# A recommendation tower on one core: the third quarter of the batch also goes by parts, with turns in a bank of their own and a new order

## The diff under test

Quarter 2 goes by parts as quarter 3 does: eight parts in place of four, two whole quarters in place of three. The whole products, sums and moves of quarter 2 go (link, top1, top2, the lane moves). The turns write to the bank pV, the permuted pairs share pZ with the cross products. The layer norm's gl is multiplied into a copy of the first layer's weights once, so the copy of a turned part needs one instruction in place of three. The second layer's bias is put into the accumulator by four products, so VectorE finishes a part with one instruction in place of two. Nearly all lists have a new order; most of the products that only filled gaps (idle_products) are gone from the middle.

```diff
+WHOLE = 2
+TAILS = PARTS * (QUARTERS - WHOLE)
...
-        pX = bank("pX")
+        pV = bank("pV")
...
-            return pX[:, 0:BLOCK * PERM * PG].rearrange("k (b t g) -> k b t g", t=PERM, g=PG)[:, :, lo:hi, :]
+            return pZ[:, 512 - BLOCK * PERM * PG:512].rearrange("k (b t g) -> k b t g", t=PERM, g=PG)[:, :, lo:hi, :]
...
+        def parts_before(n):
+
+            return max(0, PARTS * (UNITS[n].q - WHOLE) + UNITS[n].at // SIZE)
...
             def stage_z(n):
                 after(pe, cross_chosen, n)
+                after(pe, pairs_ready, parts_before(n))
...
             def turn_u(r):
                 pe.wait_ge(u_copied, r + 1)
-                pe.wait_ge(pW_free, QUARTERS + r)
+                after(pe, h1T_ready, r)
                 for cols in COLUMN_GROUPS:
-                    mm = pe.matmul(pW[cols, 0:P], u_sb[:, cols], eye_sb[:, :], start=True, stop=True)
+                    mm = pe.matmul(pV[cols, 0:P], u_sb[:, cols], eye_sb[:, :], start=True, stop=True)
                 mm.then_inc(u_turned, 1)
 
             def top1_part(r):
                 pe.wait_ge(uT_ready, r + 1)
+                if r == 0:
+                    pe.wait_ge(pW_free, WHOLE + 1)
+                    pe.wait_ge(top_in, TOP_LOADS)
+                    pe.wait_ge(w1_ready, KZ)
+                after(pe, h2_dotted, r)
...
             def turn_h1(r):
                 pe.wait_ge(h1_added, r + 1)
                 for cols in COLUMN_GROUPS:
-                    mm = pe.matmul(pW[cols, 2 * P:3 * P], h1_part[:, cols], eye_sb[:, :], start=True, stop=True)
+                    mm = pe.matmul(pV[cols, 2 * P:3 * P], h1_part[:, cols], eye_sb[:, :], start=True, stop=True)
                 mm.then_inc(h1_turned, 1)
+                width = H2 // PARTS
+                for j in range(PARTS):
+                    pe.matmul(pW[PB * j:PB * (j + 1), 3 * P:3 * P + width], ones[:, 0:PB],
+                              b2_rows[:, width * j:width * (j + 1)], start=True, stop=False, skip_group_check=True)
...
             stage_t(31)
-            top1(2, 0, 1)
-            stage_u(31)
-            top1(2, 1, 2)
-            top1(2, 2, 3)
-            top1(2, 3, 4)
+            top1_part(2)
+            link_part(3)
+            turn_h1(2)
+            permute(12)
             stage_p(14)
             stage_z(13)
-            link_part(0)
-            top2(2)
+            turn_u(3)
+            sum_u(3)
+            top2_part(2)
+            stage_u(31)
             stage_m(15)
             permute(13)
...
+            top1_part(3)
+            link_part(4)
+            turn_h1(3)
+            stage_m(16)
...
             sum_y()
...
+            def scale_w1(k):
+                act.wait_ge(top_in, TOP_LOADS)
+                act.wait_ge(bl_in, BL_LOADS)
+                act.activation(w1_scaled[:, k, :], w1_sb[:, k, :], ACT.Copy, scale=gl_sb[:, k:k + 1]).then_inc(w1_ready, 1)
...
             def place_u(r):
...
-                for k in range(KZ):
-                    a = act.activation(uT[:, k, :], pW[:, PB * k:PB * (k + 1)], ACT.Copy, scale=gl_sb[:, k:k + 1])
-                a.then_inc(uT_ready, 1)
+                act.activation(uT[:, :, :], pV[:, 0:KZ * PB].rearrange("p (k b) -> p k b", k=KZ), ACT.Copy).then_inc(uT_ready, 1)
...
             def dot_part(r):
                 dve.wait_ge(part_top2, r + 1)
-                dve.tensor_tensor(h2_part[:, 0, :], pW[:, 3 * P:3 * P + H2 // PARTS], b2_part[:, :],
-                                  ALU.add).then_inc(pW_free, 1)
-                dve.wait_ge(pW_free, QUARTERS + r + 1)
-                dve.scalar_tensor_tensor(h2_part[:, 1, :], h2_part[:, 0, :], 0.0, w3_part[:, :], ALU.max, ALU.mult,
+                dve.scalar_tensor_tensor(h2_part[:, :], pW[:, 3 * P:3 * P + H2 // PARTS], 0.0, w3_part[:, :], ALU.max, ALU.mult,
                                          accum_out=y_part[:, r:r + 1]).then_inc(h2_dotted, 1)
```

More of the change, by code:

```diff
@@ L117, in tower @@
 def tower(nc, tables, ids, bases, eye, ws, wsi, owner, gs, bs, dense, wd, gd, bd, wl, wlx, upper, gpq, bpq, fold,
-          foldx, xscale, w1, b1, w2, b2, w3, gl, bl, bl_cols, b1_parts, b2_parts, w3_parts, same, out):
+          foldx, xscale, w1, b1, w2, b2, w3, gl, bl, bl_cols, b1_parts, b2_rows_in, w3_parts, same, out):
     f32, i32 = mybir.dt.float32, mybir.dt.int32
@@ L565, in permute @@
                 pe.wait_ge(cross_chosen, crossed_by(part))
-                after(pe, pairs_ready, r)
+                after(pe, pairs_ready, part - PARTS * WHOLE)
                 pe.wait_ge(sx_ready, 1)
@@ L714, in _ @@
             idle_products(0, 1)
+            first_dense(1)
             stage_t(2)
-            first_dense(1)
+            stage_m(0)
+            first_dense(2)
             stage_u(2)
-            stage_m(0)
+            first_dense(3)
             stage_t(3)
-            first_dense(2)
             stage_u(3)
             stage_p(0)
-            first_dense(3)
+            dense_parts(0)
             stage_t(4)
-            dense_parts(0)
+            dense_parts(1)
             stage_u(4)
-            dense_parts(1)
             dense_parts(2)
+            stage_t(5)
+            stage_u(5)
             dense_parts(3)
-            stage_t(5)
             stage_m(1)
+            stage_t(6)
+            stage_p(1)
+            stage_u(6)
+            dense_parts(4)
+            stage_t(7)
+            dense_parts(5)
+            stage_u(7)
+            stage_z(0)
+            dense_parts(6)
+            dense_parts(7)
+            stage_t(8)
+            stage_m(2)
+            stage_u(8)
+            stage_p(2)
             prepare_link(0, 1)
-            stage_u(5)
-            stage_p(1)
+            stage_z(1)
             prepare_link(1, 2)
-            stage_t(6)
+            stage_t(9)
+            stage_m(3)
+            stage_u(9)
+            stage_p(3)
+            stage_t(10)
             prepare_link(2, 3)
+            stage_u(10)
             prepare_link(3, 4)
[L744 to L768, removed]
             stage_t(11)
@@ L813, in _ @@
             top1(0, 2, 3)
+            top1(0, 3, 4)
             stage_t(18)
-            top1(0, 3, 4)
+            stage_z(6)
             stage_u(18)
-            stage_z(6)
+            top2(0)
+            stage_z(7)
             stage_t(19)
             stage_m(8)
-            stage_z(7)
             stage_u(19)
             stage_p(8)
-            top2(0)
             stage_t(20)
-            idle_products(9, 1)
+            link(1, -1, 0)
             stage_u(20)
-            stage_m(9)
@@ L831, in _ @@
-            link(1, -1, 0)
+            link(1, 0, 1)
             stage_t(21)
-            stage_p(9)
-            link(1, 0, 1)
-            stage_u(21)
             link(1, 1, 2)
             link(1, 2, 3)
+            stage_m(9)
+            stage_u(21)
+            link(1, 3, 4)
             stage_t(22)
-            link(1, 3, 4)
+            stage_z(8)
             stage_u(22)
+            stage_p(9)
+            stage_t(23)
             stage_m(10)
-            stage_t(23)
-            stage_z(8)
@@ L847, in _ @@
             stage_u(23)
+            transpose_z(1)
+            permute(8)
             stage_p(10)
-            transpose_z(1)
-            stage_z(9)
+            top1(1, 0, 1)
+            top1(1, 1, 2)
+            top1(1, 2, 3)
             stage_t(24)
+            top1(1, 3, 4)
             stage_m(11)
             stage_u(24)
+            link_part(0)
+            stage_z(9)
+            stage_t(25)
             stage_p(11)
-            top1(1, 0, 1)
-            top1(1, 1, 2)
-            stage_t(25)
@@ L860, in _ @@
-            top1(1, 2, 3)
+            permute(9)
+            turn_u(0)
             stage_u(25)
+            top2(1)
+            stage_t(26)
+            sum_u(0)
             stage_z(10)
-            top1(1, 3, 4)
-            stage_t(26)
+            top1_part(0)
+            stage_u(26)
             stage_m(12)
-            stage_u(26)
-            stage_z(11)
[L869 to L884, removed]
+            stage_t(27)
+            link_part(1)
+            turn_h1(0)
+            stage_u(27)
+            stage_p(12)
+            sum_u(1)
+            permute(10)
+            turn_u(1)
+            stage_t(28)
+            top2_part(0)
+            stage_u(28)
+            stage_m(13)
+            stage_t(29)
@@ L885, in _ @@
+            stage_z(11)
+            link_part(2)
+            top1_part(1)
+            permute(11)
             stage_u(29)
+            stage_p(13)
+            turn_h1(1)
             stage_z(12)
-            stage_p(13)
+            turn_u(2)
             stage_t(30)
-            transpose_z(2)
-            permute(12)
+            top2_part(1)
+            sum_u(2)
             stage_u(30)
@@ L1039, in move_lower_lanes @@
                     if lane == 0:
-                        act.activation(rows[:, LANE_Q], kept[:, 0], ACT.Copy)
+                        act.activation(rows[:, EXTRA], kept[:, 0], ACT.Copy)
```

(244 more changed lines are left out.)

483 lines of the change are left out of this document (234 added, 249 removed).

## What the kernel has to compute

```python
x = layer_norm(dense_t @ Wd.T, gd, bd)
y = layer_norm(jnp.einsum('bnd,ed->bne', sparse_t, Ws), gs, bs)
y = jnp.einsum('bne,pn->bep', y, Wsi)
y = layer_norm(y, gsi, bsi)
y = jnp.swapaxes(y, 1, 2)
T = jnp.concatenate([x[:, None, :], y], axis=1)          # 33 vectors of 128
Z = jnp.einsum('bnd,bmd->bnm', T, T)
Zflat = Z[:, TRIL_I, TRIL_J]                              # 528 products
out = layer_norm(Zflat @ Wl.T, gl, bl)                    # 512, the first 384 used
...
h = jnp.concatenate([z, r_dense_t], axis=1)
h = jnp.maximum(h @ W_top1 + b_top1, 0.0)                 # 640 -> 512
h = jnp.maximum(h @ W_top2 + b_top2, 0.0)                 # 512 -> 256
y = h @ W_top3
```

## Baseline

| | before |
|---|---|
| median of 3 runs | 179.43 us |
| the profiled execution's own time | 178.06 us |
| its span | 176.2 us |
| TensorE busy | 152.9 us (87%) |
| VectorE busy | 131.2 us (74%) |
| ScalarE busy | 111.2 us (63%) |
| GpSimd (gathers) busy | 102.9 us (58%), over after slice 32 of 40 |
| chain that ended last | TensorE 62%, ScalarE 13%, VectorE 8%, issue 8%, GpSimd 4%, DMA 3% |

### Profiler output for the unedited kernel

The page is one execution under the profiler, slowest core; times in us unless marked ns, Lnnn a source line. Parts: engine busy times, 40 slices in busy tenths (PEclk is TensorE's granted clock), DMA queues, the critical chain, the costliest instruction groups (busy, mean ns, idle before and its releaser), DMA issues.

```text
span 176.2 us, 6074 instructions
## 1 busy us (share of the span) xinstructions
PE 152.9 (87%) x2380; PEld 106.1 (60%) x2380; DVE 131.2 (74%) x339; ACT 111.2 (63%) x355; POOL 102.9 (58%) x108
## 2 busy tenths in 40 slices
PE   6995999999887897798988899987969999988663
PEld 3383375855465675546785647665745797867451
DVE  3863428958768898889978999898597889958221
ACT  3120563664977678778867987976486987656330
POOL 2777777777777777777777777777777200000000
PEclk9999799999999999999999999999999999999999
DMA  4646762621111111111111111111111000000000
GB/s 111 181 122 168 237 174 78 212 46 24 35 23 32 24 22 34 24 30 28 33 23 33 23 30 28 24 32 24 26 29 23 19 0 7 4 4 4 4 7 1
DMA packets 8819, 8.72 MB, mean 50 GB/s; under 512 B 4477, under 2 KB 5559, under 8 KB 8791
## 3 DMA queue, kind: packets, MB, share of 16 engines
q0 software_dynamic: 3328, 3.41, 9.8%
q1 hardware_dynamic: 5319, 4.87, 9.4%
q10 hardware_dynamic: 144, 0.05, 0.1%
HBM read 8.33 MB, written 0.00 MB: 47 GB/s over the span
## 4 chain that ended last, share of the span: by engine, by line
PE 62%; ACT 13%; DVE 8%; issue 8%; POOL 4%; DMA 3%; ACTq 0%; DVEq 0%
PE pM L532 8%; PE pZ L559 7%; PE pT L520 7%; PE pL L589 6%; PE pA L544 6%; PE pW L685 4%; POOL emb L395 4%; DVE crossed L1532 3%; PE pW L619 3%; PE pT L511 3%; PE pL L607 2%; ACT embs L993 2%; PE pW L499 2%; DMA emb<-in_tables,rows_sb 2%; PE pL L631 2%
## 5 line engine op out<-in xcount | busy, mean ns | idle before, releaser
L395 POOL DMA_INDIRECT emb<-in_tables,rows_sb x104 | 102.7, 988 | 34.4 <-issue 31.4
L993 ACT ACTIVATE embs<-emb,rstd 128x64 f32<-128x64 f32 x104 | 27.9, 336 | 4.2 <-DVE rstd L1485 4.1
L532 PE MATMUL pM<-mix_sb,embs 128*128 128x192 f32 (+4 forms) x130 | 21.1, 305 | 1.8 <-ACT embs L993 1.8
L1495 DVE SCALAR_TENSOR_TENSOR y<-pA,gs_sb,shift 128x1024 f32<-128x1024 f32 (+1 forms) x17 | 20.9, 1231 | 2.0 <-PE pA L544 1.9
L532 PEld LDWEIGHTS pM<-mix_sb,embs 128*128 128x128 f32 x130 | 19.4, 191 | 4.0 <-ACT embs L993 3.2
L520 PE MATMUL pT<-gram,embT 128*128 128x128 f32 x104 | 19.2, 299 | 2.7 <-ACT embT L974 2.5
L1521 DVE TENSOR_TENSOR tx<-y,rstd 128x512 f32<-128x512 f32 (+1 forms) x34 | 21.0, 659 | 0.1
L544 PE MATMUL pA<-m_sb,ws_sb 64*128 64x512 f32 (+1 forms) x68 | 18.4, 616 | 2.8 <-ACT m_sb L1001 2.8
L974 ACT ACTIVATE embT<-pT 128x256 f32<-128x256 f32 (+1 forms) x32 | 10.9, 342 | 15.5 <-PE pT L511 15.1
L520 PEld LDWEIGHTS pT<-gram,embT 128*128 128x128 f32 x104 | 15.1, 195 | 9.3 <-ACT embT L974 6.9
L1505 DVE TENSOR_REDUCE ss<-sq 128x32 f32<-128x1024 f32 (+1 forms) x17 | 19.5, 1148 | 1.5 <-ACT sq L1007 1.5
(11 more groups left out here) (130 smaller groups left out, 237.0 us busy)
## 6 DMA issues: line engine op xcount, KB each, us to landing
emb<-in_tables,rows_sb POOLq DMA_INDIRECT x104, 2.4
w_sb<-in_w SPq DMA_DIRECT2D x5, 256.0 KB, 3.0
wl_sb<-in_wl SPq DMA_DIRECT2D x4, 256.0 KB, 4.2
dense_sb<-in_dense SPq DMA_DIRECT2D x1, 512.0 KB
w_sb<-in_w SPq DMA_DIRECT2D x1, 512.0 KB
fold_sb<-in_fold SPq DMA_DIRECT2D x1, 256.0 KB
wsi_sb<-in_wsi SPq DMA_DIRECT2D x1, 208.0 KB, 2.5
wd_sb<-in_wd SPq DMA_DIRECT2D x1, 128.0 KB
```

The source lines that it names most:

```text
L395: pool.indirect_dma_start(emb[:, q, pair, D_SPARSE * half:D_SPARSE * (half + 1)], None, tables[:, :], bass.IndirectOffsetOnAxis(rows_sb[:, ...
L532: mm = pe.matmul(pM[:, PROJ * first:PROJ * (first + count)], embs[:, u.q % 2, t, :], mix_sb[:, col:col + count, :].rearrange("p b c -> p ( ...
L993: a = act.activation(embs[:, q % 2, k, cols], emb[:, q, k, cols], ACT.Copy, scale=rstd1[:, r % 2, at:at + 1])
L1495: dve.scalar_tensor_tensor(y2[:, n % 2, 0:2 * u.size].rearrange("e (h b) c -> e h (b c)", h=2), pA[:, :].rearrange("e (h w) -> e h w", h=2 ...
```

## A guess before measuring

The last 34 us were taken to hang on TensorE's list and the hand-overs around it. 179.4 + 2 (work) - 2 (hand-overs), with about 1 us for new VectorE waits, was given as 180.2 us, range 176.0 to 184.0.

## Timing with the edit

Change in run time: +3.9%.

The change makes the kernel slower: 186.46 us (median of 4 runs, 184.37 to 188.06) against 179.81 us, a ratio of 1.0392 with the interval [1.0329, 1.0456]. Ratios are taken over each kernel's faster executions alone, so they need not be the quotient of the medians. The profiled execution, the fastest of the four, took 184.37 us with a span of 182.6 us, 6.4 us more than the span before.

What follows compares the result with a forecast made beforehand.

Steps and rivals of the forecast that it cites:

- nothing changes up to the last strip: Before the kernel's last 34 us: the forecast priced only that end, with no term for the lists ahead of it.
- The gaps: TensorE, 120 to 130 us and from 160 us on: some 7 us of added part work meets about 6 us of gaps.
- The end no shorter: After the last strip's transpose: parts 3 to 7 and part 2's layers remain, so the end is 2 us longer in work.
- new waits on VectorE: Where the second quarter's parts arrive, VectorE is nearly full: about 1 us added.
- The hand-overs: Waits after 160 us: shorter copies, one finish instruction less and turns in their own bank save together some 2 us.
- The way to the slower side: Unit 16: stage_u(31) behind a whole part's products, VectorE and ScalarE stall the shared chain; 4 us more, 183.5 us.

## Afterwards

### Why the prediction was wrong

**The main cause.** The new order of the first 23 strips makes TensorE wait in the middle, its clock falls behind some of these waits, and hardly any of it is made up. In the two traces, strips 12 to 20 took 37.8 us against 34.9, before any part of quarter 2 was linked, and TensorE came to 117 us with about 3.7 us of work still undone that before had done. With the new order up to strip 23 alone, quarter 2 whole and no dense part added, the kernel was 5.1% slower than before (188.0 us), though part of that is the seam where the two lists meet. With one entry of ScalarE's list moved in the kernel before, it was 2.3% slower, and a lag of 5.15 us at strip 24 was 5.16 us at strip 31. No single piece tried accounts for the loss: two entries of ScalarE's list put back (186.5 us), zero products in two of the waits (186.6 us) and the four dense parts of quarter 3 left out (186.9 us) gave no time back. Second come the parts: TensorE had about 5.5 us more to do for them from 117 us on and rested 2.8 us less, and with 4.9 us of their products left out the kernel took 184.7 us, 1.8 us less than the kernel with the zero products. By the traces the split is thus 3.7 and 2.7 us; by the times it isn't settled.

**The step that failed: that nothing changes up to the last strip.** The prediction counted the change only in the last part of the kernel and took it that the last strip's transpose comes when it came before, since gaps were free between 120 and 130 us. It came 5.7 us later (148.0 against 142.3 us). The new order of the middle, the four dense parts added there and the removal of the fillers that stood in it (TensorE spent 10.0 us on fillers up to 117 us before, 5.3 after) were in the change and were given no price. The stated terms also add up to 180.4 us, not to the 180.2 us that was forecast.

**The gaps: mis-sized.** About 7 us of added products were to meet some 6 us of gaps. The products were 5.5 us from 117 us on, but only 2.8 us of rest went away. TensorE's waits without a releaser grew behind 117 us, from 1.8 to 3.5 us; its other idle time fell from 9.2 to 4.7 us. So the parts did fill gaps, and new ones opened inside their groups of products. In five kernels with the same end of TensorE's list as after, such waits behind the last strip's transpose came to 4.1 to 6.2 us (3.0 after), and the end took 35.2 to 37.2 us (34.6 after). What these waits are is not shown by any run.

**The end no shorter: right.** It was said to be 2 us longer in work; from the last strip's transpose on TensorE was busy 27.6 us against 26.0, and the stretch to the end of the span is 34.6 us against 33.9. About 1 us was allowed for new waits on VectorE; TensorE's waits for VectorE behind 117 us fell instead, from 2.5 to 1.2 us.

**The hand-overs: mis-sized.** 2 us were to be gained by the one-instruction copy, the one-instruction finish and the bank for the turns. With these side changes alone the kernel took 178.75 us against 178.71. The copies got shorter as forecast (one of 254 ns for three of 286 ns), and in one pair of traces the end got 0.8 us shorter, but the time shows no gain.

**The way to the slower side.** A slower outcome of 183.5 us was foreseen, by the last strip's norm product standing behind a whole part. That product did start 5.9 us behind the transpose (0.8 before), but the mix of the last unit followed only 2.5 us later than before. The larger loss, 5.7 us, was already there when that strip began.

### What to carry to other kernels

When a change rewrites the lists of in-order engines, price the stretches that it was not meant for: follow one repeated instruction (here each strip's transpose) through both traces, and the place where the lag grows is the place of the loss. A busy share of 87% (TensorE before, 34.66 of 40 us from 60 to 100 us, with about 4 us of fillers in it) is not slack: one late entry there made a lag of 5.15 us at strip 24 that was 5.16 us seven strips on. Work taken from one engine of such a ring can become a wait of that engine (4.9 us out, nothing or about 1.8 us back). Here an order that was changed as a whole was not mended by putting one or two entries back.

### What the hardware showed that was not expected

TensorE's clock made short waits dear. Behind waits of 1.71 and 0.86 us with 1.5 us of work between, the granted clock was 0.51, 0.50, 0.50 in three windows of 1 us; behind one wait of 2.74 us two groups ran at half speed and cost 2.6 us on top of the wait. At the same place the kernel before, with a filler and a wait of 0.80 us, kept 1.00. Not every wait did it: the kernel after kept 1.00 behind a wait of 1.93 us at 70 to 72 us. The Trainium skill, "TensorE: Matmul & The Clock Gate", in "What's actually happening", says that a clock gate in front of the array halves its rate according to how busy the engine has been of late; the rows agree, with the half rate at 2.08 for 1.13 us.

The clock also fell at different places in different executions of nearly the same list: the kernel after with five zero products put into two of its waits had 0.89 from 40 to 50 us, where the kernel after had 1.00, with the same products in the list up to there.

The link products of a part cost about the same as whole: 40 instructions with a mean of 273 ns went through in 1.15 us, 4.6 us for four parts against 4.5 us for a whole quarter (1.10 and four times 0.86). The same page of the Trainium skill, in "Part 3: Packing small matmuls — row/col tiling", has it that small products in tiles of the array run side by side; the rows agree: 0.029 us a product here, against 0.11 us for each of six whole products of the same 128 columns (0.67 us). The first layer did cost more by parts, 24 products in 0.86 us, 3.4 us for four parts against 2.7 whole. The rest of what the parts cost was mainly the turns, the permutation and the bias.

TensorE also stood still inside groups of small products, with no releaser in the profile: behind the last strip's transpose 3.0 us in the trace of the kernel after and 6.2 us in that of the kernel with the five zero products, whose list there is the same. What it is stays open.
